# VectorE's passes on the transposed x ahead of the gating pass of the delayed chunk

**Profile.** The page is one execution under the profiler, slowest core; times in us unless marked ns, Lnnn a source line. Parts: engine busy times, 40 slices in busy tenths (PEclk is TensorE's granted clock), DMA queues, the critical chain, the costliest instruction groups (busy, mean ns, idle before and its releaser), DMA issues. The chain is left out here.

```text
span 4536.2 us, 55301 instructions
## 1 busy us (share of the span) xinstructions
PE 4007.8 (88%) x19160; PEld 2827.2 (62%) x19160; DVE 2786.4 (61%) x5240; ACT 1687.8 (37%) x2714; POOL 820.9 (18%) x985
## 2 busy tenths in 40 slices
PE   2699999999999999999958999999812999999998
PEld 1466666666666666666635666666512777777776
DVE  5576666777666777766635666666674554555553
ACT  1354444454444444444422222222101444444442
POOL 3121222121221212122110000000011122222221
PEclk9799999999999999999979999999855999999999
DMA  8222222322222222232120111111202454555543
GB/s 317 101 101 84 101 99 87 106 92 97 95 94 99 94 102 96 87 103 92 66 90 13 64 59 58 57 57 48 78 32 62 151 152 136 159 156 155 145 137 84
DMA packets 162511, 454.56 MB, mean 100 GB/s; under 512 B 21784, under 2 KB 24168, under 8 KB 161856
## 3 DMA queue, kind: packets, MB, share of 16 engines
q1 hardware_dynamic: 143824, 402.47, 25.4%
q0 software_dynamic: 18416, 48.55, 5.0%
HBM read 372.00 MB, written 79.44 MB: 100 GB/s over the span
## 5 line engine op out<-in xcount | busy, mean ns | idle before, releaser
L590 PE MATMUL ring<-xnh,wt 128*128 128x512 f32 x1152 | 486.9, 423 | 9.3 <-ACT xnh L737 6.5
L592 PE MATMUL ring<-xnh,wt 128*128 128x512 f32 x1152 | 461.4, 401 | 0.0
L591 PE MATMUL ring<-xnl,wt 128*128 128x512 f32 x1152 | 461.3, 400 | 0.0
L700 PE MATMUL ring<-wcf,yb 128*128 128x512 f32 x1024 | 457.7, 600 | 0.0
L929 DVE SCALAR_TENSOR_TENSOR cv<-raw,cw,cv 128x512 f32<-128x512 f32 x432 | 355.3, 822 | 97.2 <-ACT cv L773 81.7
L969 DVE TENSOR_TENSOR es<-es,gm 128x512 f32<-128x512 f32 x256 | 206.5, 812 | 310.4 <-ACT es L797 310.3
L1847 ACT CAST wdh<-wdr 128x1024 fp32r<-128x1024 f32 x176 | 184.2, 1048 | 470.8 <-PE psD L1832 289.2
L700 PEld LDWEIGHTS ring<-wcf,yb 128*128 128x128 f32 x1024 | 190.7, 191 | 215.8 <-issue 215.8
L1917 DVE TENSOR_TENSOR wdl<-wdr,wdh 128x1024 fp32r<-128x1024 f32 x176 | 215.2, 1224 | 178.0 <-ACT wdh L1847 178.0
L1945 DVE TENSOR_TENSOR al<-av,ah 128x512 fp32r<-128x512 f32 (+1 forms) x176 | 121.8, 692 | 326.5 <-ACT ah L1864 326.5
L590 PEld LDWEIGHTS ring<-xnh,wt 128*128 128x128 f32 x1152 | 223.3, 194 | 113.1 <-issue 50.4
(11 more groups left out here) (309 smaller groups left out, 8107.0 us busy)
## 6 DMA issues: line engine op xcount, KB each, us to landing
wt<-win_split SPq DMA_DIRECT2D x288, 512.0 KB, 3.2
wdr<-in_w_down SPq DMA_DIRECT2D x176, 512.0 KB, 3.8
wur<-in_w_up SPq DMA_DIRECT2D x32, 682.5 KB, 5.3
rows<-xrow SPq DMA_DIRECT2D x64, 272.0 KB, 2.1
gx<-in_x_ch SPq DMA_DIRECT2D x8, 2048.0 KB, 14.0
xc<-in_x_ch SPq DMA_DIRECT2D x16, 1024.0 KB, 5.0
xres<-in_x_tok SPq DMA_DIRECT2D x64, 256.0 KB, 3.7
tokens<-xres SPq DMA_DIRECT2D x64, 256.0 KB, 2.0
```

The source lines that it names most:

```text
L590: nc.tensor.matmul(out[:, :], wt[:, s, 0, q], xnh[:, i, :], start=(i == 0), stop=False)
L591: nc.tensor.matmul(out[:, :], wt[:, s, 0, q], xnl[:, i, :], start=False, stop=False)
L592: mm = nc.tensor.matmul(out[:, :], wt[:, s, 1, q], xnh[:, i, :], start=False, stop=(i == KC - 1))
L700: mm = nc.tensor.matmul(out[:, :], yb[:, d, :], wcf[:, d, :], start=(d == 0), stop=(d == NZ - 1))
```

**Old kernel.**

| what | value |
|---|---|
| time, median of 3 runs | 4540.18 us (4539.75 to 4542.08) |
| the profiled execution: time, span | 4538.06 us, 4536.2 us |
| TensorE (PE) busy | 4007.8 us (88%) |
| VectorE (DVE) busy | 2786.4 us (61%) |
| ScalarE (ACT) busy | 1687.8 us (37%) |
| GpSimd (POOL) busy | 820.9 us (18%) |

**Computes.**

```python
def step(h, inp):
    xt, dtt, Bt, Ct = inp
    dA = jnp.exp(dtt * A)
    h = h * dA[..., None, None] + jnp.einsum('bh,bhp,bs->bhps', dtt, xt, Bt)
    y = jnp.einsum('bhps,bs->bhp', h, Ct)
    return (h, y)
...
_, ys = lax.scan(step, h0, xs)
y = ys.transpose(1, 0, 2, 3) + D[None, None, :, None] * xh
y = y.reshape(Bb, Ltok, D_INNER)
y = y * jax.nn.silu(z)
y = y * lax.rsqrt(jnp.mean(y * y, -1, keepdims=True) + EPS) * rms_w
out = jnp.einsum('bld,cd->blc', y, out_proj_w)
```

**Patch.** VectorE's list has `xa xb` ahead of `Oyg`; it had them behind. Nothing else is changed.

```diff
-        DVE_ORDER = "Oyg xa xb gb ce a0 F0 a1 F1 a2 F2 Orv a3 Ores F3 sa F4".split()
+        DVE_ORDER = "xa xb Oyg gb ce a0 F0 a1 F1 a2 F2 Orv a3 Ores F3 sa F4".split()
```

**Effect.** Run time went up by 2.0%.

With the new order the kernel takes 4631.22 us (median of 4 runs, 4629.04 to 4634.73), against 4539.97 us for the kernel before in the same comparison. The ratio is 1.0205, with a 95% interval of 1.0191 to 1.0218: slower by 91 us, where 43 us had been forecast.

What follows compares the result with a forecast made beforehand. TensorE was taken to limit chunks 0 and 1, VectorE and ScalarE handing work back and forth chunks 2 and 3. (2.0 + 0.9) x 16 = 46 us, a little less if gaps absorb some, gave 4583 us, range 4562 to 4601.

Steps and rivals of the forecast that it cites:

- the direction: Whole kernel: slower, chance 0.89, against 0.07 for the same and 0.04 for faster.
- which wait grows: Chunk 1: the D-term matmul's 0.33 us wait for the gating pass grows by 2.4 us.
- the sum: First layer: (2.0 + 0.9) x 16 = 46 us slower, a little less if gaps absorb some.
- Net 2.0 us a block: Chunk 1: the D term's wait grows by 2.4 us, about 0.4 us comes back, net 2.0 us a block.
- given back behind the wait: Chunk 1: about 0.4 us comes back, as the state matmul no longer waits for the decay product.
- The idling in chunk 2: Chunk 2: VectorE idles about 0.9 us for the transposes, passed on by the chain through chunks 2 and 3.
- chunk 3 was put at zero: Chunk 3: earlier passes save at most 10.7 us of bank waits, but the D term waits instead; zero.
- The rival, 4530 us: TensorE's later waits swallow chunk 1's delay, 10.7 us of bank waits are saved: 4530 us; chance of faster 0.04.

**Why the prediction was wrong.**

**The main cause of the 91 us.** VectorE now does the gating pass behind four other passes. So the D term, TensorE's first product into the accumulator, waits 2.49 us for it in chunk 1 of every block, and at that wait or behind it TensorE's clock falls to half in 14 of 16 blocks. With the new order in chunk 1 alone the kernel took 4606.0 us, 63 us more than before; with that wait filled by repeats of a small product, the D term just as late, it took 4554.91 us, 14 us more. In the whole change, filling the waits of chunks 1 and 3 took the time from 4631.22 to 4593.17 us. So some 38 us of the 91 come from the low clock that the waits bring on. Some 50 us stay, against the kernel before at 4542.85 us in that comparison: the waits themselves, and VectorE's work in chunks 2 and 3, which now runs late.

**Right: the direction, and which wait grows.** The prediction said that the D term of chunk 1 stood on the edge with 0.33 us, and that the wait would grow by 2.4 us, as four passes go ahead of the gating pass. It grew to 2.49 us, by 2.16 us.

**Wrong: the sum had no term for the clock.** The prediction added up 2.0 us a block for chunk 1 and 0.9 us for chunk 2, 46 us in 16 blocks. "Net 2.0 us a block" took every product behind the wait at the length it had before. The runs show the granted clock at 0.50 behind it, transposes of 3.12 us instead of 2.03, and 181.7 us at low clock in the layer instead of 61.4. The sign stood in the trace of before, at TensorE's wait of 1.8 us near each block's end. These are its timeline there in one block, and the busy time and granted clock of two stretches behind it:

```profile
1261.62 0.49 PE L662 MATMUL ring<-cm,bm 64*128 64x128 f32 x2 [1.77 <-DVE st L974]
...
1263.31 0.63 PE L592 MATMUL ring<-xnh,wt 128*128 128x512 f32 x1
...
1266.53 0.39 PE L592 MATMUL ring<-xnh,wt 128*128 128x512 f32 x1
```

```profile
1262.50:1265.50 3.00, 3.00 (x8) 2.33 (x9) 3.00 (x8) 2.94 (x5) 0.69 (x1) 0.50 0.97 370
1266.00:1269.00 3.00, 3.00 (x14) 2.46 (x14) 3.00 (x4) 0.60 (x1) 2.84 (x4) 1.00 0.35 113
```

The clock had fallen so at 10 of 14 such waits, and the prediction read them only as idle time. By the Trainium skill ("TensorE: Matmul & The Clock Gate", section "HAM oscillation — how this bites in real kernels") a wait of some 3 to 5 us that recurs in a loop brings the slow clock on again in each round, and low-clock time costs half of itself. On the first, shorter waits did it here, 2.49 us in 14 of 16 blocks, and the measurement decides. On the second, the changed kernel with its waits filled had 106.6 us less of it, which by that rule would be an estimate of 53 us; 38 us were measured. Part of the rest went into other waits near the block's end: those for VectorE's mask product (`es`) grew from 11.9 to 17.7 us in all, and those for `xres` from 1.7 to 6.0 us. From D3 to the next D0 the time fell only from 32.37 to 31.91 us (D0 to D3 are the starts of the D terms of chunks 0 to 3).

**Chunk 1 without the clock was sized too large.** Forecast was 2.0 us a block. With the new order in chunk 1 alone and its wait filled, D0 to D1 is 2.17 us longer than before (38.67 us) and D1 to D2 is 1.05 us shorter (30.59 us), together 1.12 us longer. So 1.05 us was given back behind the wait, where the prediction had 0.4 us, from the wait for VectorE's decay product (`ce`), which went. Another wait went that the sum did not name, that of TensorE for VectorE's mask product. In the kernel before, 200 to 2400 us, it came to:

```profile
PE yacc L639 <- DVE es L969: 19.3, 33, 1.2
```

With chunk 1's wait filled it came to 16.1 us in 18 places. The two waits together explain some 0.7 us of the 1.05; the rest was not traced.

**Chunks 2 and 3 were sized too small.** The idling in chunk 2 came as forecast, 0.88 us against 0.9. But chunk 3 was put at zero, and the delay at just the idling. In the changed kernel with both waits filled, the two stretches from D2 to the next D0 are 2.65 us a block longer than before (34.63 + 31.91 against 32.39 + 31.50). In the changed kernel the D term of chunk 3 waits 1.94 us, where the wait for the bank that it replaces had come to about 1.1 us in ten blocks, and projections wait 8.1 us in all for the norm's pass on the late VectorE.

So the 46 us of the sum are near the 50 us that stay with the waits filled, but by two errors of opposite sign, which is luck; and the clock's 38 us were not in it. (In the profiled executions the layer with filled waits was 60 us longer than before, and the rest of the kernel 6 us shorter.)

**The rival, 4530 us.** The prediction's strongest case for a faster kernel had TensorE's later waits swallow chunk 1's delay, and the waits for the bank of the transposes saved. The bank's waits did go, from 10.7 to 0.3 us. But of chunk 1's delay only about half was given back (1.05 of 2.17 us with its wait filled), and TensorE's wait at the block's end stayed as it was, 25.9 us in all before and 26.5 us after.

**What to carry to other kernels.**

A new wait on an engine that is otherwise busy costs what later waits don't give back of its length, and what the clock does behind it. Look in the trace of before whether the granted clock falls behind waits of that size, and price the products there at the low clock. In this kernel the pass that frees the accumulator for the next product belongs ahead of the passes whose results are needed later, though those release a bank too. If a wait can't be removed, useful TensorE work moved into it may keep the clock: that was not tried, but even useless repeats of a small product won back 38 us here.

**What was not expected of the hardware.**

- Repeats of a product with only 51 rows of bf16 held the clock: low-clock time fell from 191.2 to 72.5 us with ten more of them a block, and the kernel from 4606.0 to 4554.91 us.
- The length of the wait does not settle whether the clock falls. Over the first 15 blocks, it fell at 10 of 15 waits of 1.94 us in chunk 3 of the changed kernel, and at none of 8 such waits with the new order in chunk 3 alone. At the wait of 1.8 us near the block's end it fell 10 of 14 times before and 14 of 15 times after. What else decides was not tested.
- VectorE's slow passes moved. In the traces the decay product (L957) took 1498 ns in the mean before and 1212 ns after, while the mask product (L969) went from 812 to 956 ns. GpSimd's sums, which follow from the gating pass by way of ScalarE's squares, ran beside both before and beside the mask product alone after. By the Trainium skill ("GPSIMD Engine Reference", section "1. Specifications", the table row on SBUF interfaces) GpSimd shares its SBUF interfaces with VectorE, with contention for VectorE instructions that have two SBUF inputs. Both products are such, and the rows agree: in the changed kernel the mask products with no GpSimd work beside them took 691 ns in the mean, those with GpSimd work beside more than half of their time 1361 ns. In all the decay products took 18 us less and the mask products 38 us more, and no run here isolates it.
